# First modulation as columns, q/k/v weight by tiles, loads on three queues, 17 units before the first round, keys in runs

**Trace summary.** How to read it: one execution, slowest core, us unless ns; L and a number is a source line. 1 busy time by engine, 2 the same in 40 slices (tenths; PEclk the granted TensorE clock), 3 DMA queues, 4 the chain that set the end, 5 groups by cost and what they waited for, 6 DMA issues and landing times.

```text
span 511.4 us, 11342 instructions; the slowest of 8 cores (502.7 to 511.4 us)
## 1 busy us (share of the span) xinstructions
PE 447.9 (88%) x3883; PEld 366.1 (72%) x3883; DVE 265.1 (52%) x576; ACT 183.1 (36%) x454; POOL 102.3 (20%) x87
## 2 busy tenths in 40 slices
PE   3648384989799969999898999999999999999995
PEld 0137263768588758888677888888888888888884
DVE  0484386757676554558968755444422542242223
ACT  1163243437766454567553323112211221111110
POOL 4310027020698940012650000000000000000000
PEclk9969787979799959999999999999999999999999
DMA  7999778442857736223410020010000100010001
GB/s 169 259 229 208 171 180 181 97 107 61 196 140 164 229 74 160 68 54 99 136 49 1 7 89 0 3 47 1 1 1 2 47 1 1 3 47 0 1 1 48
DMA packets 32735, 42.64 MB, mean 83 GB/s; under 512 B 4826, under 2 KB 23779, under 8 KB 32550
## 3 DMA queue, kind: packets, MB, share of 16 engines
q1 hardware_dynamic: 31254, 36.58, 29.4%
q0 software_dynamic: 1424, 5.33, 4.0%
HBM read 29.82 MB, written 2.36 MB: 63 GB/s over the span
## 4 chain that ended last, share of the span: by engine, by line
PE 64%; DMA 9%; SPq 9%; DVE 7%; issue 7%; ACT 4%; DVEq 0%; ACTq 0%
PE ps L1210 20%; PE ps L1238 20%; PE ps L1099 9%; DMA big<-qkv_out 6%; PE ps L1132 4%; SPq L477 4%; PE ps L1182 3%; DMA big<-L_cond_qkv_w 3%; PE ps L1023 2%; SPq L461 2%; PE ps L1148 1%; SPq L381 1%; ACT probs_h L741 1%; DVE qkv_out L868 1%; PE ps L1139 1%
## 5 line engine op out<-in xcount | busy, mean ns | idle before, releaser
L1238 PE MATMUL ps<-big 128*128 128x288 f16 x864 | 117.0, 286 | 0.2 <-DVE big L973 0.2
L1238 PEld LDWEIGHTS ps<-big 128*128 128x128 f16 x864 | 84.4, 98 | 19.9 <-issue 0.5
L764 ACT ACTIVATE big<-ps,f_bias 128x256 f32<-128x256 f32 x72 | 34.1, 474 | 170.2 <-PE ps L1210 163.8
L1099 PE MATMUL ps<-xh,big 128*128 128x256 f16 (+1 forms) x504 | 71.0, 291 | 17.4 <-DVE qkv_out L868 13.3
L971 DVE CAST big<-big 128x256 f16<-128x256 f32 x72 | 21.1, 293 | 114.7 <-ACT big L764 114.5
L1099 PEld LDWEIGHTS ps<-xh,big 128*128 128x128 f16 (+1 forms) x504 | 51.1, 104 | 28.1 <-issue 20.4
L1210 PE MATMUL ps<-xh,w_l 128*128 128x256 f16 x360 | 51.1, 273 | 0.0
L1210 PE MATMUL ps<-xh,w_h 128*128 128x256 f16 x360 | 51.1, 273 | 0.0
L1210 PE MATMUL ps<-xl,w_h 128*128 128x256 f16 x288 | 43.2, 273 | 0.0
L868 DVE SCALAR_TENSOR_TENSOR qkv_out<-ps,qkv_out 128x256 f16<-128x256 f32 (+1 forms) x56 | 23.2, 417 | 37.2 <-ACT qkv_out L714 37.1
L714 ACT ACTIVATE qkv_out<-ps 128x256 f16<-128x256 f32 (+1 forms) x56 | 21.8, 388 | 53.3 <-DMA big<-qkv_out 43.8
(11 more groups left out here) (151 smaller groups left out, 682.4 us busy)
## 6 DMA issues: line engine op xcount, KB each, us to landing
big<-qkv_out SPq DMA_DIRECT2D x128, 64.0 KB
tok<-L_cond_fc_w POOLq DMA_DIRECT2D x9, 576.0 KB, 5.5
w_l<-L_cond_ada_w SPq DMA_DIRECT2D x8, 576.0 KB, 10.0
stage_gates<-L_cond_fc_w SPq DMA_DIRECT2D x6, 576.0 KB, 4.7
big<-L_cond_qkv_w SPq DMA_DIRECT2D x4, 448.0 KB, 12.6
tok<-x SPq DMA_DIRECT2D x8, 216.0 KB, 13.8
out<-tok SPq DMA_DIRECT2D x3, 576.0 KB, 2.8
big<-L_cond_qkv_w SPq DMA_DIRECT2D x4, 416.0 KB, 14.7
```

Of the source, the lines that this page charges most:

```text
L764: act.activation(gelu[:, m % 3, :], ps[:, fc1_bank(m), 0:QT], ACT.Gelu, bias=f_bias[:, m:m + 1], scale=1 / WSCALE).then_inc(gelu_done, 1)
L1099: last = pe.matmul(ps[0:m, bank, 0:QT], wa[:, b * P:b * P + m], xa[:, quarter(a)], start=(i == 0), stop=(i == PASSES - 1))
L1238: last = pe.matmul(ps[:, 2 * u + k, 0:HALF], ga[:, m % 3, u * P:(u + 1) * P], wa[:, m, k * HALF:(k + 1) * HALF], start=(m == 0 and i == 0) ...
```

**Starting point.**

| what | value |
|---|---|
| three runs | 513.93, 513.09, 511.3 us (median 513.09) |
| profiled execution | 512.95 us, span of the slowest core 511.4 us |
| spans of the cores | 502.7 to 511.4 us, granted clock 0.936 to 0.959 |
| TensorE busy | 447.9 us, 88% of the span |
| VectorE, ScalarE, GpSimd busy | 265.1, 183.1, 102.3 us |
| TensorE busy in 0 to 110 us | about 68 us |
| DMA busy share in 0 to 110 us, bytes | nearly full to 60 us, 20.29 MB |
| waits of TensorE on ada_w loads | 12.6 us |
| waits of TensorE on the low parts of units | 13.3 us |
| waits of ScalarE on stores of units, 37 to 110 us | 37.8 us, 14 times |

**Task.**

```python
ada = silu(c) @ ada_w + ada_b
shift_msa, scale_msa, gate_msa, shift_mlp, scale_mlp, gate_mlp = split(ada, 6, axis=1)
h = layernorm(x) * (1 + scale_msa[:, None, :]) + shift_msa[:, None, :]
qkv = (h @ qkv_w + qkv_b).reshape(n, t, 3, H, DH)
q, k, v = qkv[:, :, 0], qkv[:, :, 1], qkv[:, :, 2]
attn = softmax(einsum('nthd,ntkd->nthk', q * DH ** -0.5, k))   # over the 16 heads of one token
out = einsum('nthk,ntkd->nthd', attn, v).reshape(n, t, d)
x = x + gate_msa[:, None, :] * (out @ proj_w + proj_b)
h = layernorm(x) * (1 + scale_mlp[:, None, :]) + shift_mlp[:, None, :]
x = x + gate_mlp[:, None, :] * (gelu(h @ fc1_w + fc1_b) @ fc2_w + fc2_b)
```

**Modification.** The first two modulation vectors are made directly as columns (weight tile stationary, one column moving) where they were made as a row, copied and transposed. The q/k/v weight is reordered on the host into 14 tiles, padded, and loaded, and split into its high and low part, in seven pairs of tiles; the first units wait only for their own pair. The loads of ada_w, of this weight and of four later ada_w jobs are issued by ScalarE, five more by GpSimd; SyncE keeps x (three loads where there were sixteen) and the stores. 17 units, not 24, are ahead of the first round, the other ada_w jobs and the gates go into rounds 0 to 6, and rounds 0 to 5 get 11 units where they had 5. Keys are written with the eight token groups innermost, so that the score matmul reads them in runs of eight elements; ScalarE and VectorE write the key tiles with a stride for it. Queries keep their layout. The high part of the last chunk of the input is taken later in a unit's passes, so that it starts before the last low part is there.

```diff
-TILES_BESIDE = [1, 1, 1, 1, 1, 0, 0, 2, 2, 2, 2, 2, 2, 2, 0, 2, 2, 2, 2, 2, 2, 2, 0, 0, 0, 0, 0, 0, 0, 0, 0, 0, 0, 0, 0]
+TILES_BESIDE = [2, 2, 2, 2, 2, 1, 0, 2, 2, 2, 2, 2, 2, 2, 0, 2, 2, 2, 2, 2, 2, 2, 0, 0, 0, 0, 0, 0, 0, 0, 0, 0, 0, 0, 0]
 HALVES_BESIDE = [0, 0, 0, 0, 0, 0, 0, 0, 0, 0, 0, 0, 0, 0, 0, 0, 0, 0, 0, 0, 0, 0, 1, 1, 1, 1, 1, 1, 1, 0, 0, 1, 1, 1, 0]
-JOB_AFTER = [4, 6, 7, 8, 10, 11, 14, 24, 25]
+ADA_AFTER = {0: "J1", 1: "J6 J2", 2: "W3 J3", 3: "J7 J8", 4: "J4", 5: "J9"}
+GATES_BESIDE = 6
+JOB_AFTER = [6, 7, 9, 12, 13, 14, 15, 23, 24]
 NORM_AFTER = 34
 
-BESIDE = ["B2", "B3", "B4", "Y1", "J0", "", "W1", "J5", "L L J1", "L J6", "L L", "Y2", "J2 J7 J3 W2 J4", "", "", "L", "L J8", "L", "", "J9 Y3", "W3 L L", "", "G L"]
+BESIDE = ["B2", "Y1", "B3", "W1", "B4 L", "L", "B5 L", "L", "B6 L", "", "", "", "", "Y2", "J0", "W2", "Y3 J5"]
...
+        wq_h = big[:, 0:WQ].rearrange("p (f c n) -> p f c n", f=FT, c=KC)
+        wq_l = big[:, WQ:2 * WQ].rearrange("p (f c n) -> p f c n", f=FT, c=KC)
...
-        qk_block = qk_in.rearrange("p s k h (e b) -> p s k (h e) b", e=E)
+        q_block = qk_in[:, :, 0].rearrange("p s h (e b) -> p s (h e) b", e=E)
+        k_block = qk_in[:, :, 1].rearrange("p s h (b e) -> p s b h e", e=E)
...
+        def stored_order(dst, src, top, f):
+
+            m = features(f)
+            if f < FULL or f >= V_TILE:
+                return [(dst[0:m], src[0:m], top[0:m])]
+            natural = REM if f == 2 * FULL else 0
+            by_block = dst[natural:m].rearrange("p (b e) -> p e b", e=E), src[natural:m].rearrange("p (e b) -> p e b", e=E)
+            keys = [by_block + (top[natural:m].rearrange("p (b e) -> p e b", e=E),)]
+            return [(dst[0:natural], src[0:natural], top[0:natural])] * (natural > 0) + keys
...
+            sp.dma_start(cond_c[:, :], cond[0]).then_inc(cond_in, 16)
+            sp.dma_start(tok[:, 0:TQ, :], x_blocks[0][:, 0:TQ, :]).then_inc(x_in[0], 16)
+            for at, b in ((0, qkv_b), (FT * P, proj_b), (FT * P + D, fc2_b)):
+                n = b.shape[0]
+                sp.dma_start(bias_f[:, at:at + n], b.rearrange("(a n) -> a n", a=1).broadcast_to([2, n])).then_inc(bias_loaded, 16)
+            sp.dma_start(f_bias[:, :], fc1_b).then_inc(f_in, 16)
+            sp.wait_ge(ada_acc, KC)
+            sp.dma_start(tok[:, TQ:2 * TQ, :], x_blocks[0][:, TQ:2 * TQ, :]).then_inc(x_in[1], 16)
...
-            load(0)
-            load(KC)
...
-            ADA_LOADS = {1: 1, 2: 6, 4: 2, 5: 3, 7: 7, 9: 4, 11: 8}
...
+                    if a == 0 and b == FULL:
+                        sp.dma_start(tok[:, 2 * TQ:NT, :], x_blocks[0][:, 2 * TQ:NT, :]).then_inc(x_in[2], 16)
...
+                if step == "B" and a == PAIRS - 2:
+
+                    pool.wait_ge(wq_high, PAIRS - 1)
+                    pool.wait_ge(ada_acc, KC)
+                    for j in range(4, ADA_JOBS - 1):
+                        for rows, src in jobs[j][0]:
+                            pool.dma_start(job_room(j, rows, src), src).then_inc(stage_in[stage_signal(j)], 16)
...
+            for c in range(KC):
+                if c == 3:
+                    act.dma_start(wq_stage[:, 0:2], qkv_w[:, 0:2]).then_inc(wq_in[0], 16)
+                if c < KF:
+                    act.dma_start(ada_stage[:, c, :], ada_w[c * P:(c + 1) * P, 0:MSA]).then_inc(ada_in[c], 16)
+            act.dma_start(ada_stage[0:REM, KF, :], ada_w[KF * P:D, 0:MSA]).then_inc(ada_in[KF], 16)
+            act.dma_start(ada_stage[REM:REM + 1, KF, :], ada_b[0:MSA].rearrange("(a n) -> a n", a=1)).then_inc(ada_in[KF], 16)
+            act.wait_ge(cond_in, 16)
             act.wait_ge(consts_set, 1)
             act.activation(silu_c[:, 0:KF], cond_c[:, 0:KF], ACT.Silu)
             act.activation(silu_c[0:REM, KF:KC], cond_c[0:REM, KF:KC], ACT.Silu).then_inc(silu_done, 1)
+            for g in range(1, PAIRS):
+                act.dma_start(wq_stage[:, 2 * g:2 * g + 2], qkv_w[:, 2 * g:2 * g + 2]).then_inc(wq_in[g], 16)
+            for j in range(4):
+                for rows, src in jobs[j][0]:
+                    act.dma_start(job_room(j, rows, src), src).then_inc(stage_in[stage_signal(j)], 16)
...
-            def high_weights(half, c):
-                act.wait_ge(wq_in[half][c], 16 if c < KF else 32)
-                act.activation(wq_h[:, c, WQ_HALVES[half]], wq_stage[half][:, c, :], ACT.Copy, scale=WSCALE).then_inc(wq_high, 1)
+            def high_weights(g):
+                act.wait_ge(wq_in[g], 16)
+                act.activation(wq_h[:, 2 * g:2 * g + 2], wq_stage[:, 2 * g:2 * g + 2], ACT.Copy, scale=WSCALE).then_inc(wq_high, 1)
...
+                    for to, of, _ in stored_order(dst, ps[:, fill_bank("U", a, b), 0:QT], dst, b):
+                        last = act.activation(to, of, ACT.Copy, scale=QSCALE / WSCALE)
+                    last.then_inc(u_high, 1)
...
+            def low_weights(g):
+                dve.wait_ge(wq_high, g + 1)
+                for r, c in ((slice(0, P), slice(0, KF)), (slice(0, REM), slice(KF, KC))):
+                    at = (r, slice(2 * g, 2 * g + 2), c)
+                    last = dve.scalar_tensor_tensor(out=wq_l[at], in0=wq_stage[at], scalar=WSCALE, in1=wq_h[at], op0=ALU.mult, op1=ALU.subtract)
+                last.then_inc(wq_low, 1)
...
+                if step == "D":
+
+                    bank = fill_bank("G", a, 0)
+                    dve.wait_ge(gates_mm, a + 1)
+                    if a < 2:
+                        dve.tensor_scalar(gates[:, a, 0:G_MAIN], ps[:, bank, :], 1 / WSCALE, None, ALU.mult).then_inc(gates_set, 1)
+                    else:
+                        take_columns(SHIFT_MLP, ps[:, bank, G_COLUMNS:])
+                        dve.tensor_scalar(gates[:, :, G_MAIN:D], ps[:, bank, 0:G_COLUMNS].rearrange("p (k n) -> p k n", k=2),
+                                          1 / WSCALE, None, ALU.mult).then_inc(gates_set, 1)
...
+            def first_columns(c):
+
                 r = slice(0, P if c < KF else REM + 1)
                 pe.wait_ge(ada_in[c], 16 if c < KF else 32)
-                for at in range(0, MSA, 512):
-                    n = min(512, MSA - at)
-                    last = pe.matmul(ps[0:1, ROW_BANK + at // 512, 0:n], silu_c[r, c:c + 1], ada_stage[r, c, at:at + n],
-                                     start=(c == 0), stop=(c == KC - 1))
+                for v in range(2):
+                    for k in (*range(KF), KC, KF):
+                        at, width = ((k * P, P) if k < KF else (D - P, P) if k == KF else (KF * P, REM))
+                        last = pe.matmul(ps[0:width, BANK_V, v * COLUMN + k:v * COLUMN + k + 1], ada_stage[r, c, v * D + at:v * D + at + width],
+                                         silu_c[r, c:c + 1], start=False, stop=(c == KC - 1 and v == 1 and k == KF))
                 last.then_inc(ada_acc, 1)
 
             pe.wait_ge(consts_set, IDENTITY_SET)
-            pe.wait_ge(bias_loaded, 64)
-            pe.transpose(ps[:, 1, 0:MF], f_rows, ident[0:MF, 0:MF]).then_inc(f_turned, 1)
-
-            pe.wait_ge(row_copied, 2)
-            for v in range(2):
-                for k in range(KC):
-                    dst = ps[:, BANK_V, v * KC + k:v * KC + k + 1]
-                    if k < KF:
-                        last = pe.transpose(dst, ada_row[:, v * D + k * P:v * D + (k + 1) * P], ident[0:1, 0:1])
-                    else:
-                        pe.transpose(dst, ada_row[:, (v + 1) * D - P:(v + 1) * D], ident[0:1, 0:1])
-                        last = pe.transpose(dst[0:REM], ada_row[:, v * D + KF * P:(v + 1) * D], ident[0:1, 0:1])
-            last.then_inc(cols_mm, 1)
+            pe.matmul(ps[:, BANK_V, 0:2 * COLUMN], ident[0:REM, :], ident[0:REM, REM:REM + 2 * COLUMN], start=True, stop=False)
+            pe.wait_ge(silu_done, 1)
+            first_columns(0)
+            first_columns(1)
+            pe.wait_ge(ln1_norm, 1)
+            for k in range(KC):
+                turn([tok[:, u] for u in range(TQ)], first_bank(0, k), k, ln1_mm, True)
+            for c in range(2, KC):
+                first_columns(c)
...
-                        pe.wait_ge(wq_low, KC)
-                        pe.wait_ge(bias_in, 16 * 6)
-                        pe.wait_ge(consts_set, CONSTANTS)
-                        pe.wait_ge(f_copied, 1)
+                        pe.wait_ge(bias_split, 3)
+                        pe.wait_ge(consts_set, XB_SET)
+                    if a == 0 and b % 2 == 0:
+                        pe.wait_ge(wq_low, b // 2 + 1)
                     if b == 0:
-                        pe.wait_ge(ln1_low, (a + 1) * KC)
-                    if n == FT // 2:
-                        pe.wait_ge(wq_low, 2 * KC)
+                        pe.wait_ge(ln1_high, (a + 1) * KC)
...
-                        last = pe.matmul(ps[:, BANK_S + a % 2, k * P:(k + 1) * P], qk_block[0:QKM, s, 0, :, at],
-                                         qk_block[0:QKM, s, 1, :, at], start=True, stop=True)
```

(92 more changed lines are left out.)

197 lines of the change are left out of this document (81 added, 116 removed).

**Predicted.** TensorE was taken to bound the rounds, but not the stretch before them. From 513.1 us, 10 us net at the front (35 less 25 moved) and 14.7 us for keys gave 488.4, say 489 us, 8 in 10 between 473 and 504.

**After the run.** Slower: a run takes 1.5% more time than it did.

The changed kernel took 521.12 us (median of four, 519.72 to 521.29), the kernel before 512.68 us beside it: ratio 1.0152, 95% interval 1.0112 to 1.0193. It is 1.5% slower, where 489 us was forecast.

What follows compares the result with a forecast made beforehand.

Steps and rivals of the forecast that it cites:

- Keys in runs: Score matmuls in the rounds: reading keys in runs of eight halves their time, 0.46 us a round over 32 rounds, 14.7 us.
- From the first unit to the first scores: Ahead of the rounds: stores no longer behind loads in SyncE's queue, first scores at about 75 us, 35 us sooner.
- The moved work: Seven units, gates and seven turns of x: about 25 us of TensorE work move into already full rounds.
- The rival that blamed the crowded rounds: Stores stay slow, first scores near 105 us, keys no faster, moved 25 us lengthen rounds: about 520 us; slower given 0.06.

**Why the prediction was wrong.**

**The main cause: the first unit starts late.** It was forecast at about 27 us, 10 us sooner than in the kernel before, because it would need only ada_w, a quarter of x and one pair of weight tiles. It starts at 43.9 us, 6.9 us later. That the data would be there was right: x is there at 10.3 us, and TensorE does not wait for ada_w. What the engines do with it was put at nothing.
- The modulation made as columns is 120 float32 matmuls of one column, 0.21 us each, 25 us of TensorE. The row before the change was 30 wide matmuls in their place, a copy and a dozen small transposes. 72 of the column matmuls, 15 us, run after x has been turned, directly ahead of the modulation.
- About 10 of these 25 us are the clock. In the change it stays at its lower level, 1.2 GHz, until 47.7 us on the slowest core; in the kernel before it rises to 2.4 GHz between 11.5 and 14.6 us on every core, during the wide matmuls of the row. Another core of the change had a short stretch at 2.4 GHz, and 29 column matmuls ran in 3.2 us there instead of 17, so all 120 would take about 15 us at that level (an estimate, 25.4 x 17 / 29). No run made them all at it.
- The bias arithmetic, spread over 96 partitions of 30 columns before and over 2 partitions of 2944 columns now, takes GpSimd 22.8 us instead of 0.76. Beside it VectorE's normalization takes 8.4 us instead of 2.5, and the split of the first weight pair 7.45 us; with the arithmetic cut to 16 columns, which leaves most of the biases out of the result, they take 1.07 and 1.55 us, and the first unit starts at 39.9 us.

With the row back as well, the first unit starts at 30.4 us and the kernel takes 507.74 us beside 514.35 (ratio 0.9875, 0.9853 to 0.9898), against 1.0152 for the change. The two together cost 2.8%, about 14 us, more than the whole loss. Taken away in this order, the bias arithmetic accounts for about 3 us of it (ratio 1.0090, 1.0060 to 1.0120, which just overlaps the 1.0112 to 1.0193 of the change) and the columns for about 11; the row was not put back alone.

The Trainium skill, "SBUF — State Buffer", section "Who interferes with whom", says that VectorE and GpSimd share one pair of memory ports, which one instruction locks to its end, for VectorE operations in a mode that uses both pairs or with two inputs in SBUF. The trace agrees for the normalization: its second instruction takes 7.9 us and ends 0.3 us after GpSimd's 7.97 us operation, and both instructions together fall from 8.40 to 1.07 us when that operation is short. It agrees less well for the split of the weight, which has two inputs in SBUF: its first instruction takes 1.21 us beside a GpSimd operation that is already running, as it does without one (1.23), and its second ends after 6.3 us, 1.2 us before GpSimd's is over. The "GPSIMD Engine Reference", section "Architecture", also of the Trainium skill, says that each of GpSimd's 8 cores works on 16 partitions of its own. The trace agrees with what follows from it, that few partitions save nothing and the columns count: 2 x 2944 took 7.97 us, 96 x 30 took 0.32.

**Keys in runs gain nothing net.** The step was that four score matmuls save 0.46 us in each of 32 rounds, 14.7 us nearly all on the path, and that the strided writes cost little off the path. The saving was sized rightly (0.92 to 0.43 us). The cost was not off the path. A key tile's copy takes 1.3 us instead of 0.4, first on ScalarE, then on VectorE, and TensorE may not fill that bank again before both are done. With the keys alone laid out as before, the changed kernel took 518.44 us beside 514.35 (ratio 1.0078, 1.0056 to 1.0101), 0.7% less than with them. With the keys alone changed, the kernel before took 516.21 us beside 513.48 (1.0025, 0.9982 to 1.0068). So the term was +4 us here, not -14.7. From the 17th to the 32nd round the gain is hardly there either: 68.4 us in the change against 67.6 before.

The Trainium skill, "SBUF — State Buffer", section "Specifications (TRN2)", gives memory lines of 16 bytes, of which an access should hit each at least twice for full speed. The trace agrees on both sides: reads of eight float16 in a row halve the score matmuls, and writes of single float16 at a step of 16 bytes make a copy of 256 columns take 1.3 us instead of 0.38.

**From the first unit to the first scores the size was right, the reason only in part.** Stores no longer behind loads were to shorten this stage to 75 - 27 = 48 us from 73; it took 49.1 us. But stores did still stand behind loads. Half of x, 1.15 MB, was issued at 59.8 us in SyncE's own queue and about 2.6 MB of ada_w from 63.4 us in GpSimd's, and a store took 8.45 us from 77.7 us. The size was not worked out from rows, so that it came out is partly luck. And the stage hangs on the first unit, so the first scores came at 93.0 us, not 75.

**The moved work was sized somewhat high, and moving it was no loss.** The prediction counted seven units and 25 us; six were moved, since the kernel before has 23 units ahead of the first round. With the old keys the first eight rounds take 52.3 us against 33.7 in the kernel before, so about 19 us went in; the slow key copies make it 59.0. The rival that blamed the crowded rounds came out at the right total, about 520 us, by the wrong way: its first scores were to stay near 105 us and came at 93.0, its keys were to read no faster and read in half the time, and with the six units put back the kernel was slower still, 526.28 us beside 514.35 (ratio 1.0242, 1.0200 to 1.0284; averaged over the cores of one execution, 1.0 us slower than the change).

**The sum.** Forecast: 488.4 us. The first scores came 18.0 us later than forecast (93.0 against 75), 16.9 of them by the first unit; the moved work took 6.4 us less (18.6 against 25); the keys were 18.5 us worse (+3.8 against -14.7). 488.4 + 18.0 - 6.4 + 18.5 = 518.5, against 521.1 measured; 2.6 us stay unassigned.

What stays open: which of stores, their issue and the copies holds the 49 us before the first scores. With 17 units in it the stage took 47 to 51 us on the slowest core of every changed kernel, whether the first unit started at 30 us or at 45. Starting the ada_w and x loads some 20 us earlier, where the DMA engines were nearly idle, left the first scores at 95.1 us, since a store then waited 11.0 us behind those loads.

**What to carry to other kernels.**

Before work is moved to an engine because "it is idle there", price the instruction in its new shape: here the products of one column kept TensorE busy as long as the loading of their weights did (25.4 and 25.2 us), and on GpSimd two long rows cost thirty times what many short ones did (22.8 against 0.76 us). Ask at which clock it will run: rows of the same instruction in a short stretch at the other level tell what the clock costs. Price it also for its neighbour, since a long GpSimd operation can hold VectorE (8.40 us for 1.07). A layout that makes the reader faster can make the writer slower; when the writer's copy releases a bank of the reader's engine, it is on the path, however low its share of busy time. And the start of a kernel is a chain: 13.5 us taken from the first unit came back as 14 us of the whole.

**What the runs showed that was not expected.**

- 120 float32 matmuls with one moving column take 25.4 us, 0.21 us each, with the weight loads (25.2 us busy) beside them. The 30 matmuls that make the same numbers as a row are 13.1 us busy, and 18 of them were done while the last chunks of ada_w were still on their way.
- Those column matmuls, issued without a gap for 10 and for 15 us, ran at the 1.2 GHz level throughout on six of the eight cores, whose clock first rose between 47.0 and 50.7 us, and on the other two but for a short stretch at 25 to 29 us. Later in the kernel, at 139 to 143 us, matmuls of the same shape take 0.84 us for eight with the granted clock at 1.00, and 1.79 us for eight with it at 0.50.
- One GpSimd multiplication of 2 x 2944 float32 takes 7.97 us, one of 96 x 30 takes 0.32 us.
- VectorE's normalization of 2 x 576 columns takes 1.07 us with GpSimd's operations cut to 16 columns, 2.48 us in the kernel before, where GpSimd sets memory beside it, and 8.40 us beside that GpSimd operation.
- Moving loads into a stretch where the DMA engines were nearly idle (busy share 0.31 from 50 to 62 us) brought the first scores no nearer (95.1 us against 93.0).
